# Two bidirectional-scan stages with preparation and main part in one block; orders changed in the experts between them

**Trace summary.** How to read it: one execution, slowest core, us unless ns; L and a number is a source line. 1 busy time by engine, 2 the same in 40 slices (tenths; PEclk the granted TensorE clock), 3 DMA queues, 4 the chain that set the end, 5 groups by cost and what they waited for, 6 DMA issues and landing times. The chain is left out here.

```text
span 4150.7 us, 66710 instructions
## 1 busy us (share of the span) xinstructions
PE 3636.8 (88%) x20880; PEld 3011.3 (73%) x20880; DVE 2395.7 (58%) x4749; ACT 1742.8 (42%) x3045; POOL 1926.1 (46%) x1595
## 2 busy tenths in 40 slices
PE   7699969999999999995637999999888679999998
PEld 7467658888888888984525777777677557777776
DVE  6488833333333333334875777777533367777776
ACT  2477623333333333331015655655433245555553
POOL 2588623334333343325823455454355434545443
PEclk9899989999999999996558999999999889999998
DMA  8133221111111111104831111111155411111211
GB/s 293 47 102 105 91 79 50 53 49 54 50 44 60 42 50 50 40 25 125 270 118 56 56 56 51 56 54 50 42 156 166 127 53 55 53 54 52 58 50 32
DMA packets 201059, 319.31 MB, mean 77 GB/s; under 512 B 21808, under 2 KB 143408, under 8 KB 200704
## 3 DMA queue, kind: packets, MB, share of 16 engines
q1 hardware_dynamic: 180800, 262.95, 19.9%
q0 software_dynamic: 18432, 50.36, 3.9%
q10 hardware_dynamic: 1600, 3.15, 0.2%
HBM read 179.59 MB, written 136.77 MB: 76 GB/s over the span
## 5 line engine op out<-in xcount | busy, mean ns | idle before, releaser
L1107 POOL TENSOR_TENSOR m_ht_lo<-m_act,m_ht_hi 128x492 fp32r<-128x492 f32 x320 | 399.9, 1250 | 859.7 <-DVE m_ht_hi L1057 859.7
L1143 ACT ACTIVATE m_gate<-m_pG,m_gate_bias 128x492 f32<-128x492 f32 x320 | 215.1, 672 | 906.3 <-PE m_pG L1192 886.7
L1063 DVE SCALAR_TENSOR_TENSOR m_prod<-m_pH,m_cols,m_gate 128x492 f32<-128x492 f32 x320 | 233.5, 730 | 576.0 <-ACT m_gate L1143 450.3
L1209 PE MATMUL m_pO<-m_w_hi,m_ht_hi 128*123 128x256 f32 x1280 | 362.0, 283 | 1.6 <-issue 1.3
L1209 PE MATMUL m_pO<-m_w_hi,m_ht_lo 128*123 128x256 f32 x1280 | 359.2, 281 | 0.0
L1209 PE MATMUL m_pO<-m_w_lo,m_ht_hi 128*123 128x256 f32 x1280 | 358.7, 280 | 0.0
L1894 POOL TENSOR_TENSOR mb_seg_hi<-mb_da_hi,mb_upto 128x1024 fp32r<-128x1024 f32 x64 | 120.8, 1888 | 411.0 <-DVE mb_yz L2000 367.0
L1894 POOL TENSOR_TENSOR mf_seg_hi<-mf_da_hi,mf_upto 128x1024 fp32r<-128x1024 f32 x64 | 120.8, 1888 | 401.9 <-DVE mf_yz L2000 360.7
L1192 PE MATMUL m_pH<-m_xt_hi,m_w_hi 128*128 128x492 f32 x640 | 246.2, 385 | 10.9 <-issue 10.9
L1192 PE MATMUL m_pH<-m_xt_lo,m_w_hi 128*128 128x492 f32 x640 | 247.8, 387 | 0.0
L1192 PE MATMUL m_pG<-m_xt_lo,m_w_hi 128*128 128x492 f32 x640 | 247.4, 387 | 0.0
(11 more groups left out here) (456 smaller groups left out, 10788.3 us busy)
## 6 DMA issues: line engine op xcount, KB each, us to landing
m_raw<-in_w_experts SPq DMA_DIRECT2D x32, 768.0 KB, 5.0
dram_buf<-zeros SPq DMA_DIRECT2D x41, 480.0 KB, 6.3
m_x_in<-dram_buf SPq DMA_DIRECT2D x40, 492.0 KB
dram_out<-m_out SPq DMA_DIRECT2D x40, 492.0 KB
dram_xt<-c_xt SPq DMA_DIRECT2D x32, 512.0 KB, 4.9
mf_xt<-dram_xt SPq DMA_DIRECT2D x64, 256.0 KB, 2.7
mb_xt<-dram_xt SPq DMA_DIRECT2D x64, 256.0 KB, 2.7
dram_buf<-zeros SPq DMA_DIRECT2D x32, 320.0 KB, 3.6
```

What stands on the lines that cost most here:

```text
L1063: v.scalar_tensor_tensor(out=prod[hc % 2][:], in0=pH[hc % 2][:], scalar=cols[:, 0, bass.ds(e, 1), hc:hc + 1].rearrange("p o c -> p (o c)") ...
L1107: p.tensor_tensor(ht[1][:, hc, :], act_f[hc % 2][:], ht[0][:, hc, :].bitcast(F32), ALU.subtract).then_inc(h_low.sem, 1)
L1143: a.activation(gate[hc % 2][:], pG[hc % 2][:], ACT.Identity, bias=gate_bias[u][:, hc:hc + 1]).then_inc(gated.sem, 1)
L1209: last = t_.matmul(pO[half][0:GP, t, :], ht[a][:, hc, sub * GP:(sub + 1) * GP], pj(b, u, hc), start=(t == 0 and hc == 0 and n == 0), stop= ...
```

**Old kernel.**

| what | us |
|---|---|
| median of 3 runs | 4156.92 (4147.85 to 4164.17) |
| profiled execution: time, span | 4152.7, 4150.7 |
| PE busy in the whole span | 3636.8 (88%) |
| DVE, ACT, POOL busy | 2395.7, 1742.8, 1926.1 |
| PE busy in 3010 to 3260 (experts) | 203.82 of 250, granted clock 0.95 |
| PE busy in 3340 to 3400 (start of the backward scan) | 45.45 of 60, granted clock 0.83 |
| PE busy in 3400 to 4080 (backward scan) | 630.92 of 680, granted clock 1.00 |

**Task.**

```python
zxbcdt = x @ in_w.T                     # z 512, xBC 640, dt 8 heads
dt = softplus(zxbcdt[..., -8:] + dt_bias)
xBC = silu(causal_conv4(xBC))           # x 512, B 64, C 64
S = S * exp(dt * -exp(A_log)) + dt * x * B        # per token and head
y = S @ C + Dp * x
y = y * silu(z); y = y * rsqrt(mean(y*y) + eps) * norm_w
out = y @ out_w.T
# experts: 32 of them, at most 320 tokens each
y = (silu(buf @ w_gate) * (buf @ w_up)) @ w_down
```

**Modification.** In a scan both blocks become one. The head of each engine's program is the former preparation, dealt out anew: ScalarE makes the high parts of the weights, GpSimd the low ones, VectorE keeps the chain of dt. The sums of dt over a tile move into step 7 of the pipeline. Buffers of the preparation share memory with `decay`. Besides, the skip products of odd tiles move ahead of the turning of the next tile, and in the experts the orders of stages change and the rows are loaded one step earlier.

```diff
@@ experts_l1
-                pipelined(sp, 4, E1, 4, (0, load_weights), (1, load_rows), (3, store))
+                pipelined(sp, 5, E1, 4, (0, load_rows), (0, load_weights), (4, store))
...
+                def hidden_high(it):
                     dve.wait_ge(down.sem, down.at(it.g - 2))
                     for k in range(KD):
                         dve.wait_ge(mul.sem, mul.at(it.g, k + 1))
...
-                pipelined(dve, 4, E1, 4, (1, weights_high), (2, hidden), (1, lows))
+                pipelined(dve, 4, E1, 4, (1, weights_high), (2, hidden), (1, lows), (2, hidden_high))
...
-                pipelined(act, 4, E1, 4, (2, gates), (3, keep), (1, high_part))
+                pipelined(act, 4, E1, 4, (2, gates), (1, high_part), (3, keep))
...
-                pipelined(pe, 4, E1, 4, (2, up_products), (3, down_products), (1, turn))
+                pipelined(pe, 4, E1, 4, (2, up_products), (1, turn), (3, down_products))
@@ mixer
-        with ExitStack() as early:
...
-            with nc.Block() as block:
...
-                    dve.wait_ge(loaded, 80)
-                    done(v.tensor_copy(w[0][:], w_raw[:]))
-                    done(v.tensor_tensor(w[1][:], w_raw[:], w[0][:].bitcast(F32), ALU.subtract))
...
@@ sync
+                sp.dma_start(rows[:], head_rows.rearrange("p (v h) -> p v h", h=NH)).then_inc(rows_in, 16)
+                sp.dma_start(w_raw[:], in_w.rearrange("(k p) e -> p k e", p=P)).then_inc(w_in, 16)
+                sp.dma_start(conv[:], conv_cols.rearrange("p (c w) -> p c w", c=CX)).then_inc(consts_in, 16)
+                sp.dma_start(norm_c[:], norm_cols).then_inc(consts_in, 16)
+                sp.dma_start(ow_raw[:], out_w.rearrange("(k p) e -> p k e", p=P)).then_inc(consts_in, 16)
                 pipelined(sp, DEPTH, NT, 8, (13, store), *residuals, (0, load))
@@ gpsimd, ahead of its pipeline
...
+                pool.wait_ge(w_high, 1)
+                p.tensor_tensor(w[1][:], w_raw[:], w[0][:].bitcast(F32), ALU.subtract).then_inc(w_low, 1)
+                pool.wait_ge(ow_high, 1)
+                p.tensor_tensor(ow[1][:], ow_n[:], ow[0][:].bitcast(F32), ALU.subtract).then_inc(ow_low, 1)
+                pool.wait_ge(prep, DA_PARTS)
@@ vector, ahead of its pipeline: the chain of dt, 13 operations
+                dve.wait_ge(rows_in, 16)
+                done(v.tensor_tensor(t1[:], dt_raw[:, :, dt_col:dt_col + NH], row(0), ALU.add))
...
-                          *experts, (11, outputs), (11, gated), (6, first_chunk), (11, new_state), (6, second_chunk))
+                          *experts, (11, outputs), (11, gated), (6, first_chunk), (11, new_state), (6, second_chunk), (7, fades))
@@ scalar, ahead of its pipeline
+                act.wait_ge(prep, AFTER_BIAS)
+                a.activation(t2[:], t1[:], ACT.Abs).then_inc(own_act, 1)
+                act.wait_ge(own_act, 1)
+                a.activation(t2[:], t2[:], ACT.Exp, scale=-1.0)
+                a.activation(rows[:, 1, :], rows[:, 1, :], ACT.Exp).then_inc(own_act, 1)
+                act.wait_ge(w_in, 16)
+                a.activation(w[0][:], w_raw[:], ACT.Copy).then_inc(w_high, 1)
+                act.wait_ge(prep, AFTER_GROW)
+                a.activation(whole[:], grow[:], ACT.Ln).then_inc(own_act, 1)
...
-                          (6, activate_first), (9, decays_late))
+                          (6, activate_first), (9, decays_late), (7, spreads))
@@ tensor
+                def dt_sums(it):
+                    if first(it):
+                        pe.wait_ge(made, 7)
+                        pe.wait_ge(prep, AFTER_DA)
+                        for place, m in zip(DT_BANKS, (upto, past, ones)):
+                            i = t_.matmul(bank[place][:, 0:NT * NH], m[:], da[:].rearrange("p t h -> p (t h)"), start=True, stop=True)
+                        i.then_inc(dt_pe, 1)
...
                 def project_early(it):
+                    if first(it):
+                        pe.wait_ge(w_high, 1)
+                        pe.wait_ge(w_low, 1)
...
-                def scan_tile(it):
+                def skip(it):
                     pe.wait_ge(y_first.sem, y_first.at(it.q))
                     pe.wait_ge(y_sum.sem, y_sum.at(it.g - 1))
                     for c in range(CC):
                         t_.matmul(pY[:, c * P:(c + 1) * P], ...)
+                def skip_odd(it):
+                    if it.b % 2:
+                        skip(it)
+                def scan_tile(it):
+                    if it.b % 2 == 0:
+                        skip(it)
...
-                pipelined(pe, DEPTH, NT, 8, (12, turn_y), (13, project_out), (11, scan_state), (9, sums_early), (6, project_early), (10, turn_tokens),
+                pipelined(pe, DEPTH, NT, 8, (7, dt_sums), (12, turn_y), (13, project_out), (11, scan_state), (9, sums_early), (6, project_early), (11, skip_odd), (10, turn_tokens),
                           (11, scan_tile), (8, project_z), (11, add_tile), (9, sums_late), (5, project_late))
```

More of the change, by code:

```diff
@@ L1653, in mixer @@
         pY = bank[7][:]
-        loaded, made, prep, prep_pe, prep_act = sem("loaded"), sem("made"), sem("prep"), sem("prep_pe"), sem("prep_act")
+        rows_in, w_in, consts_in = sem("rows_in"), sem("w_in"), sem("consts_in")
+        made, prep, dt_pe, dt_act, dt_done = sem("made"), sem("prep"), sem("dt_pe"), sem("dt_act"), sem("dt_done")
+        w_high, w_low, own_act, skips, ow_high, ow_low = sem("w_high"), sem("w_low"), sem("own_act"), sem("skips"), sem("ow_high"), sem("ow_low")
         x_loaded = [sem(f"x_loaded{i}") for i in range(2)]; r_loaded = [sem(f"r_loaded{i}") for i in range(2)]
@@ L1718, in lanes @@
             return ap.rearrange("p (b t) -> p b t", b=BATCH)
-        with ExitStack() as early:
[L1721 to L1724, removed]
-            with nc.Block() as block:
[L1726 to L1758, removed]
-                    dve.wait_ge(loaded, 80)
-                    done(v.tensor_copy(w[0][:], w_raw[:]))
-                    done(v.tensor_tensor(w[1][:], w_raw[:], w[0][:].bitcast(F32), ALU.subtract))
[L1763 to L1817, removed]
-                    for n, m in enumerate((upto, past, ones)):
-                        i = nc.tensor.matmul(bank[n][:, 0:NT * NH], m[:], da[:].rearrange("p t h -> p (t h)"), start=True, stop=True)
-                    i.then_inc(prep_pe, 1)
@@ new lines, in mixer @@
+        decay_all = sb("decay_all", [P, 4, NH, P]); decay = [decay_all[:, i] for i in range(4)]
+        w_raw = decay_all[:].rearrange("p a h t -> p (a h t)")[:, 0:KD * NO].rearrange("p (k e) -> p k e", k=KD)
+        ow_raw = decay_all[:].rearrange("p a h t -> p (a h t)")[:, KD * NO:KD * NO + CC * D].rearrange("p (c e) -> p c e", c=CC)
+        ow_n = sb("ow_n", [P, CC, D])
+        da = sb("da", [P, NT, NH]); t1 = sb("t1", [P, NT, NH]); t2 = sb("t2", [P, NT, NH])
+        past = sb("past", [P, P]); ones = sb("ones", [P, P]); fade = sb("fade", [P, NT, NH]); whole = sb("whole", [P, NT, NH])
@@ L1823, in mixer, with first @@
+        DT_BANKS = (5, 6, 7)
+        AFTER_BIAS, AFTER_GROW, AFTER_DA, DA_PARTS = 1, 2, 11, 13
+        def first(it):
+            return isinstance(it.g, int) and it.g == 0
         xt = two("xt", [P, BATCH, 2, KD, P], F32R)
@@ L1826, in mixer @@
         seg = [two("seg_hi", [P, NH, P], F32R), two("seg_lo", [P, NH, P], F32R)]
-        decay = [sb(f"decay{i}", [P, NH, P]) for i in range(4)]; gm = sb("gm", [P, P]); mix = two("mix", [P, NH, P])
+        gm = sb("gm", [P, P]); mix = two("mix", [P, NH, P])
         b_tok = two("b_tok", [P, P]); xdt = two("xdt", [P, DI]); xw = [sb(f"xw{i}", [P, DI]) for i in range(BATCH)]
@@ L1900, in fade_state @@
                         pair = it.b // 2
+                        if first(it):
+                            pool.wait_ge(dt_done, 1 + BATCH)
+                            Carrier.carry(pool)
                         pool.wait_ge(renewed.sem, renewed.at(it.q - 2))
@@ L1941, in _ @@
                 experts = [(9, index), (10, gather)] if pick else [(9, place), (10, send)] if scatter else []
+                p.memset(upto[:], 1.0).then_inc(made, 1)
+                p.memset(past[:], 1.0).then_inc(made, 1)
+                p.memset(ones[:], 1.0).then_inc(made, 1)
+                pool.wait_ge(made, 3)
+                d = -1 if backward else 1
+                p.affine_select(out=upto[:], in_=upto[:], compare_op=ALU.is_ge, fill=0.0, base=0,
+                                pattern=[[d, P]], channel_multiplier=-d).then_inc(made, 1)
+                p.affine_select(out=past[:], in_=past[:], compare_op=ALU.is_gt, fill=0.0, base=0,
+                                pattern=[[-d, P]], channel_multiplier=d).then_inc(made, 1)
+                p.memset(state[:], 0.0).then_inc(made, 1)
+                p.memset(u[:], 0.0).then_inc(made, 1)
+                pool.wait_ge(made, 7)
+                pool.wait_ge(w_high, 1)
[3 more added lines that the diff above has]
+                pool.wait_ge(prep, DA_PARTS)
```

(60 more changed lines are left out.)

**Predicted.** PE was taken to set the pace of all three stages touched, busy over 80% of the time. Savings of 42 (experts) + 40 (scan starts) + 40 (skip products) = 122 us gave 4035 us, between 3990 and 4085.

**Outcome.** Faster: a run takes 3.3% less time than it did.

The changed kernel takes 4018.95 us (median of 4 runs, 4010.35 to 4022.88), where the kernel before took 4152.39 in the same comparison: 133 us less, ratio 0.9671, 95% interval 0.9652 to 0.969. The profiled execution took 4015.93 us, with a span of 4013.8.

A forecast was written before the change was run, and what follows sets the result against it.

The forecast's parts named there:

- Experts: 42 us forecast: In the experts, PE's waits for the rows' low part and landing, plus short issue gaps, would go: about 42 us.
- 39 us of waits of PE: In the experts: 25.8 us waiting for the low part of the turned rows and 13.1 us for rows to land.
- some 3 us of short gaps: In the experts: some short issue gaps of PE beside the 39 us of waits, bringing the saving to about 42.
- rows loaded a step earlier would be there in time: In the experts: rows loaded one step earlier arrive before PE needs them, so its 13.1 us of landing waits go.
- Start of the scans: 20 us each forecast: At each scan's start: first projection 24 us sooner, less 4 us for a slower filling; 20 per scan, 40 for both.
- The first projection was to come 24 us sooner: At each scan's start: first projection after about 17 us instead of 41, needing only x and both weight parts.
- The price in the filling: In each scan's filling pipeline: dt sums and the exponentials behind them interrupt it, an estimated 4 us.
- Skip products: 20 us per scan forecast: In the scans: odd tiles' skip products fill PE's 24.8 us of waits before turning tokens; 20 kept per scan, 40 both.
- other engines may take some of it back: In the scans: reason for keeping only 20 of the 24.8 us of PE's waits before turning tokens.
- The feared case: Scans' filling held up by over the 41 us saved, skip products waiting for VectorE's sum: 4185 us; slower given 0.02.

**Why the prediction was right in direction and range, and which term was off.**

The main cause of the 133 us is that PE, which sets the pace of the experts and of both scans, lost waits in three separate places: the edit of the experts' orders and loads alone gave 55.5 us, the merged block of the scans alone 43.3, the earlier skip products alone 35.5, and these sum to the whole within their intervals.

*Experts: 42 us forecast, 55.5 measured alone. This is the term that was mis-sized.* The forecast added up 39 us of waits of PE, for the low part of the rows and for their landing, and some 3 us of short gaps. With the experts' edit alone, the 39 us of waits went in full. The gaps were put too small: they fell from 8 us to 1 between the first and the last up product. And the sum took the time between waits as fixed, while PE was busy 214.0 us over the same 1485 matmuls, where it had been 226.5. For 7 of these 12.5 us the clock is the reason: before, PE had five stretches in the experts, after its start, in which matmuls started 0.27 us apart instead of 0.14, at the lower clock. Without the waits there is no such stretch after the start: the granted clock is 1.00 throughout 3030 to 3234. The other 5 us weren't traced to a cause. The stage from first to last up product thus became 58 us shorter. That rows loaded a step earlier would be there in time was right, and it is a condition and no addition: with the new orders but the old place of the loads, the kernel took 4313.92 us, 159.7 slower than before, because each expert then went through a ring of store, load, turning and down products.

*Start of the scans: 20 us each forecast, 43.3 together measured with the merge alone.* The first projection was to come 24 us sooner; it came 26.4 and 26.7 sooner, since ScalarE made the high part in 2.12 us instead of the estimated 2.8, and began it 6.3 us after the first load instead of 9. The price in the filling, from the first projection to the first turning of y, was put at 4 us and is 6 per scan. That the sum came so close to 40 is in part luck: gain and price were both put some 2 us too low. The forecast gave the dt sums and exponentials in step 7 of the pipeline as the price. Of the 6 us, 2 to 3 are something that it didn't name: two operations of VectorE took 4.01 and 2.76 us instead of 0.69 while GpSimd subtracted. With the low part of the first weights made by VectorE itself, the filling took 48.7 and 49.1 us instead of 51.5 and 51.2, and the first turning of y came 3.0 and 2.4 us sooner. The trace offers the exponentials of step 7, with two further table loads of ScalarE at 1.28 us each, for the other 3 to 4 us; no run took them away, so this is argued and not shown.

*Skip products: 20 us per scan forecast, 35.5 together measured alone.* From first to last turning of y the scans became 22.7 and 16.2 us shorter, 38.9 together; in the trace of that kernel a slower filling of the backward scan, at a granted clock of 0.53 near its end, took 4.7 back. The skip products filled the gap: PE's wait for the low part of y in the backward scan fell from 24.8 to 2.6 us. That other engines may take some of it back was right: a wait for ScalarE's decay, at a later stage of PE, grew from 3.2 to 15.1 us there (from 1.8 to 9.2 in the forward scan, which kept more: 22.8 us against 16.2).

The feared case, a filling longer by more than the 41 us during which a scan had begun without a projection, was far away: 6 us.

**What to carry to other kernels.**

When PE sets the pace, removing its waits can bring more than their sum: look first whether matmul starts lie further apart in places, since the waits may cost clock besides. A stage moved earlier in an engine's order needs its inputs moved earlier too; follow the in-order issuing queue round, and check whether the load stands behind a store that waits for the stage's own output. When an idle engine takes over preparation, check which of the busy engine's operations run at the same time.

**What the runs showed of the hardware.**

VectorE's operations with two inputs in the on-chip buffer (SBUF) made no headway while a subtraction of GpSimd that had begun before them ran there. The one that began at 3210.14 took 4.01 us and ended 0.54 us after GpSimd's, which ran from 3208.56 to 3213.61; the same operation took 0.69 us with GpSimd idle. The next one to begin behind a subtraction, at 3215.38, ended 0.55 us after it. One that began at 3214.65, 0.33 us before that subtraction, took its usual 0.69 us. In the forward scan the same two operations took 3.93 and 2.77 us. The reciprocal, which has one input, took 3.35 us with and without GpSimd beside it. The Trainium skill (SBUF — State Buffer, "SBUF: two separate sides") says that VectorE and GpSimd share a pair of ports as an exclusive lock, held for a whole instruction, and that an operation of VectorE with two such inputs contends for it with one of GpSimd that reads there; the trace agrees, with 4.01 us against 0.69.

A table load of ScalarE took 1.28 us wherever it appeared in these scans. The three exponentials of step 7, at 0.6 us each, came between two such loads, at 3230.63 and 3234.89.
